# Value products of two units in one block, with two score banks and four maxima banks, in a causal attention

### Which function is being tuned?

```python
q = jnp.einsum(...)   # B=4, S=1024, 16 heads x 16; k, v: 4 heads, repeated 4 times
scores = jnp.einsum('bqhd,bkhd->bhqk', q, k) * scale
scores = jnp.where(causal[None, None], scores, jnp.finfo(scores.dtype).min)
probs = jax.nn.softmax(scores, axis=-1)
attn = jnp.einsum('bhqk,bkhd->bqhd', probs, v).reshape(B, S, NH * HD)
```

### What was edited?

The value products of two neighbouring units are issued as one block of eight matmul pairs, at every eighth slot instead of every fourth, six blocks per step instead of twelve. The first unit of a block keeps its distance of two units behind the scores, the second has one. One PSUM bank goes from the scores to the maxima: two for the scores, four for the maxima.

```diff
--- before.py
+++ after.py
@@ -1108,12 +1108,13 @@
 MAX2 = [(h, i, c) for first in (True, False) for h in range(GROUP) for i, c in MAXU if (i < BANK // P) == first]
 LAG2 = 10
 RING2 = 16
-TRAIL = 2
+TRAIL = 1
+PV_UNITS2 = 2
 MAX_START = 6
 TAKE2 = (24, 8)
 HALF_MAX = (16, NU2)
 TURN_SLOTS = (MAX_START + 20, MAX_START + 3)
-SCORE_BANKS, MAX_BANKS = 3, 3
+SCORE_BANKS, MAX_BANKS = 2, 4
 STACKS_HELD = 3
 ZERO_ROWS, ZERO_FIRST = 4, 2
 ZERO_STEPS = TOK // (P * ZERO_ROWS)
@@ -1349,19 +1350,24 @@
                 pe.matmul(SC[k % SCORE_BANKS][:, a:], K[q][0:STACK + 2, j * P:(j + 1) * P], Q[q][0:STACK + 2, c, h, a:],
                           start=True, stop=True).then_inc(s["scores_ready"], 1)
 
-            def output(n2, p2, unit):
-
-                c, j = UNITS[unit]
-                a = first_col(c, j)
-                if j == 0:
-
-                    pe.wait_ge(s["OT_copied"], n2 * 2 + c + 2)
-                pe.wait_ge(s["exp_done"], n2 * NU2 + (unit + 1) * GROUP + SCORE_BANKS)
-                if is_diag(c, j):
-                    pe.wait_ge(s["masked"], n2 * (GROUP * ST_N) + (j + 1) * GROUP)
-                for h in range(GROUP):
-                    pe.matmul(O[32 * h:32 * h + 32, a:], V[p2][:, j, :], probs[(unit * GROUP + h) % RING2][:, a:],
-                              start=(j == 0), stop=(j == (c + 1) * 4 - 1)).then_inc(s["pv_done"], 1)
+            def output(n2, p2, last):
+
+                units = range(last + 1 - PV_UNITS2, last + 1)
+                for unit in units:
+                    c, j = UNITS[unit]
+                    if j == 0:
+
+                        pe.wait_ge(s["OT_copied"], n2 * 2 + c + 2)
+                pe.wait_ge(s["exp_done"], n2 * NU2 + (last + 1) * GROUP + SCORE_BANKS)
+                masks = [j for c, j in (UNITS[unit] for unit in units) if is_diag(c, j)]
+                if masks:
+                    pe.wait_ge(s["masked"], n2 * (GROUP * ST_N) + (masks[-1] + 1) * GROUP)
+                for unit in units:
+                    c, j = UNITS[unit]
+                    a = first_col(c, j)
+                    for h in range(GROUP):
+                        pe.matmul(O[32 * h:32 * h + 32, a:], V[p2][:, j, :], probs[(unit * GROUP + h) % RING2][:, a:],
+                                  start=(j == 0), stop=(j == (c + 1) * 4 - 1)).then_inc(s["pv_done"], 1)
 
             def turn_out(n, c):
                 pe.wait_ge(s["OT_copied"], n * 2 + c + 3)
@@ -1393,7 +1399,7 @@
             def step(n1, n2, n3, p):
                 for k in range(NU2):
                     unit = k // GROUP - TRAIL
-                    last_head = k % GROUP == GROUP - 1
+                    last_head = k % GROUP == GROUP - 1 and unit % PV_UNITS2 == PV_UNITS2 - 1
                     if n2 is not None and k > 0:
                         scores(n2, k)
                     if n3 is not None and last_head and unit < 0:
```

### Where does the old version spend its time?

How to read it: one execution, slowest core, us unless ns; L and a number is a source line. 1 busy time by engine, 2 the same in 40 slices (tenths; PEclk the granted TensorE clock), 3 DMA queues, 4 the chain that set the end, 5 groups by cost and what they waited for, 6 DMA issues and landing times. The chain is left out here.

```text
span 2555.5 us, 43427 instructions
## 1 busy us (share of the span) xinstructions
PE 2249.7 (88%) x12472; PEld 1437.2 (56%) x12472; DVE 1691.0 (66%) x4493; ACT 1411.2 (55%) x3180; POOL 1084.6 (42%) x1796
## 2 busy tenths in 40 slices
PE   4899999999999999999983669999999757999992
PEld 2666667666676666766651323333333645888881
DVE  6777773677737777377618868898987375444444
ACT  3666663666636666366525836676767443333333
POOL 0254552544525544255532713333322105666664
PEclk7999999999999999999996969999999867999996
DMA  2011010111101110011102642232220532333334
GB/s 95 18 27 31 20 31 15 30 28 24 27 16 30 28 30 20 15 31 31 31 18 108 250 108 63 64 63 63 47 54 20 187 121 57 51 52 52 52 53 142
DMA packets 195029, 140.60 MB, mean 55 GB/s; under 512 B 138000, under 2 KB 170384, under 8 KB 193648
## 3 DMA queue, kind: packets, MB, share of 16 engines
q1 hardware_dynamic: 178896, 119.14, 16.7%
q0 software_dynamic: 15904, 18.70, 4.7%
HBM read 66.54 MB, written 43.19 MB: 43 GB/s over the span
## 5 line engine op out<-in xcount | busy, mean ns | idle before, releaser
L294 POOL TENSOR_TENSOR a_A<-a_A,a_P 128x512 f32<-128x512 f32 (+3 forms) x320 | 306.8, 959 | 279.2 <-PE a_O L633 268.4
L1259 ACT ACTIVATE b_P<-b_SC 128x512 f32<-128x512 f32 (+3 forms) x768 | 327.7, 494 | 169.2 <-PE b_SC L1349 165.4
L463 ACT ACTIVATE a_P<-a_SC 128x512 f32<-128x512 f32 (+3 forms) x640 | 292.1, 469 | 172.7 <-PE a_SC L616 166.3
L521 DVE CUSTOM_DVE_ANT_0 a_MX<-a_MX,a_causal 128x128 f32<-128x128 f32 (+3 forms) x512 | 248.3, 501 | 149.1 <-PE a_MX L689 143.6
L333 POOL TENSOR_SCALAR_AFFINE_SELECT a_P<-a_P 128x128 f32<-128x128 f32 x448 | 169.5, 384 | 337.1 <-ACT a_P L463 332.9
L1189 POOL TENSOR_SCALAR_AFFINE_SELECT b_P<-b_P 128x128 f32<-128x128 f32 x512 | 146.3, 292 | 363.2 <-ACT b_P L1259 352.4
L615 PE MATMUL a_SC<-a_QR,a_KR 128*128 128x512 f32 (+3 forms) x768 | 295.2, 388 | 5.7 <-DMA a_QS<-a_minusT 3.4
L689 PE MATMUL a_MX<-a_KR,a_QR 128*128 128x512 f32 (+3 forms) x768 | 270.5, 361 | 27.4 <-DVE a_peak L521 24.1
L1385 PE MATMUL b_MX<-b_K,b_Q 96*128 96x512 bf16 (+3 forms) x768 | 252.0, 340 | 38.4 <-DMA b_Q<-stack_rows 23.7
L1297 DVE CUSTOM_DVE_ANT_0 b_MX<-b_MX,b_causal 128x128 f32<-128x128 f32 (+3 forms) x512 | 244.4, 503 | 31.8 <-PE b_MX L1385 29.6
L616 PE MATMUL a_SC<-a_QS,a_KS 65*128 65x512 f32 (+3 forms) x768 | 264.6, 348 | 0.0
(11 more groups left out here) (274 smaller groups left out, 4466.0 us busy)
## 6 DMA issues: line engine op xcount, KB each, us to landing
stack_rows<-p_stk SPq DMA_DIRECT2D x32, 640.0 KB, 3.4
a_inv<-inv_rows SPq DMA_DIRECT2D x128, 128.0 KB, 3.0
a_W<-in_w_pair SPq DMA_DIRECT2D x34, 384.0 KB, 3.7
W<-in_w SPq DMA_DIRECT2D x8, 1024.0 KB, 7.8
n_x<-in_x SPq DMA_DIRECT2D x4, 1024.0 KB, 9.1
a_fold<-a_total SPq DMA_DIRECT2D x256, 1.0 KB, 1.8
p_x<-in_x SPq DMA_DIRECT2D x4, 1024.0 KB, 8.8
done_rows<-b_zeros SPq DMA_DIRECT2D x8, 512.0 KB, 4.2
```

Source lines behind the costliest of these rows:

```text
L294: eng.tensor_tensor(acc[h][c][:, a:], acc[h][c][:, a:], buffer(n, h)[:, a:], ALU.add).then_inc(added[h], 1)
L463: act.activation(buffer(n, h)[:, a:], SC[h][:, a:], ACT.Exp, scale=DH1 ** -0.5).then_inc(s["exp_done"], 1)
L521: dve.tensor_tensor_reduce(MX[c % MAX_BANKS1][:, 0:w], MX[c % MAX_BANKS1][:, 0:w], causal[:, BANK - w:], 1.0, 3 * NEG, ALU.add, ALU.max, p ...
L1259: act.activation(probs[k % RING2][:, a:], SC[k % SCORE_BANKS][:, a:], ACT.Exp, scale=DH2 ** -0.5).then_inc(s["exp_done"], 1)
```

### How long did it take before?

| what | value |
|---|---|
| median of three runs | 2559.64 us |
| profiled execution, own time / span | 2557.21 / 2555.5 us |
| TensorE busy (matmuls) | 2249.7 us, 88% |
| VectorE busy | 1691.0 us, 66% |
| ScalarE busy | 1411.2 us, 55% |
| GpSimd busy | 1084.6 us, 42% |

### Did it help?

Run time went up by 1.5%.

The changed kernel takes 2591.73 us (median of four runs, 2589.82 to 2600.67) against 2555.43 us for the kernel before, measured beside it: a ratio of 1.0154 by all runs (the two medians alone give 1.0142), 95% interval 1.0134 to 1.0175. It is slower by 36 us.

A forecast was written before the change was run, and what follows sets the result against it. TensorE, 96% busy, was taken to bound the kernel; +5.0 - 1.5 - 0.8 = +2.7 us a step over 16 steps gave +43 us, shaded to +40: 2599 us, range 2550 to 2640.

The forecast's parts named there:

- ScalarE, at 0.71 busy: Second attention: ScalarE has room at 0.71 busy, but idles during most of a block, then faces eight slots on two score banks.
- eight slots in a row on two banks: Runs of eight slots: the last six pay, 0.8 to 1.0 us a run at 512 columns, 4.5 us a step.
- The cycle of a bank: Score bank: score 0.38, exponential 0.605, wake-ups with weight load 0.15 to 0.25; about 1.2 us for two slots.
- ScalarE's two copies of the outputs: Output copies on ScalarE in each step: no longer hidden, adding 0.5 us.
- The six saved block overheads: Value products: twelve blocks become six, saving 0.10 us ahead of and about 0.15 us inside each, 1.5 us a step.
- VectorE's waits: Maxima in each step: four banks take away part of roughly 1 us of waits for VectorE, 0.8 us in the sum.
- Sixteen equal steps: Second attention: a steady rhythm of sixteen steps of 30 us, each losing 2.7 us, +43 us in all.

### Why was the prediction right on direction and size, and which of its steps missed?

The main cause of the outcome: with two score banks a bank's cycle (score written, exponential taken, next score released) is longer than the two slots that TensorE leaves for it. It takes 1.07 us; two 512-wide slots of a score and a maximum take 0.87 us. Taking one bank from the scores and giving it to the maxima, with the value products unit by unit as before, made the kernel 30 us slower (2586.59 us, ratio 1.0120). Leaving out the exponential for the last 128 columns of the wider tiles, 0.11 us each, gave the changed kernel back 22 of its 36 us, while the kernel before, with the same shortening, gained nothing that can be measured; exponentials of at most 256 columns gave back 31 us.

- **That ScalarE, at 0.71 busy, would become what TensorE waits for: right.** The waits of score weight loads for ScalarE rose from 44 to 104 us in 300 us of the trace. The Trainium skill, page "Perfetto Trace Analysis", section Optimization Strategy, says that a gap repeating on the engine that should be saturated can mean that there isn't enough SBUF or PSUM for the next tile. Here the trace agrees: a gap of 0.2 us in every second slot (1.07 against 0.87), at a busy share of ScalarE that did not rise.
- **That the cost comes with eight slots in a row on two banks: only in part.** The forecast put the cost on the long runs that the joined blocks make. With two score banks and runs of four slots, as the blocks were before, 30 of the 36 us were already lost; joining the blocks on top of that made the runs longer and the blocks shorter by nearly the same, about 5 us in all (2586.59 to 2591.73), with intervals that overlap.
- **The cycle of a bank, given as about 1.2 us: too long.** The estimate had 0.15 to 0.25 us for the wake-ups and the weight load. Measured are 0.39 (score) + 0.03 + 0.605 + 0.05 = 1.07 us, so 0.54 us a slot and not 0.6. With the last six slots of six runs paying 0.11 us each that is 4.0 us a step and not 4.5. The table below bears this out: the runs grew by 4.4 us a step with the output copies, where the sum had 5.0.
- **ScalarE's two copies of the outputs, no longer hidden, 0.5 us a step: about right, from one of the two.** Around the copy in the 512-wide run the next score came 0.98 us after the one before it, where the two distances there were 0.57 and 0.55 us in the kernel before. At the copy in the 256-wide run it was 0.69 us, against 0.72.
- **The six saved block overheads, 0.25 us each or 1.5 us a step: right at the blocks, and no gain in the time.** A block of two 512-wide units takes 1.86 us against twice 1.00, and one switch of 0.10 us is gone. Joining the blocks alone, with three banks for the scores and three for the maxima, saved 1.7 us a step there; but its runs grew by 3.2 us, in which the scores hardly waited for ScalarE and the maxima waited more for VectorE, and it was 19.6 us slower (2575.75 us). With the exponentials cut to 256 columns the changed kernel was only level with the kernel before cut in the same way (29.7 and 29.8 us in most steps). That the waits for VectorE took up the gain is argued from the lists of waits, not shown by a run.
- **VectorE's waits, 0.8 us a step taken away by the fourth maxima bank: right as to the waits** (52 to 6 us in 300 us); with the banks moved alone the distances across the blocks shrank by 1.1 us a step, which fits, though no run sets this part apart. The joined blocks need the bank: without it the waits for VectorE rose to 81 us. At equal pace, with exponentials of at most 256 columns, they were 20 us with four maxima banks and joined blocks, 55 with three and single blocks. This is the likely reason why the two halves of the change don't add: joined blocks alone +20 us, banks alone +30 us, both +36 us.
- **Sixteen equal steps: wrong.** From the first to the last reduction of the peaks the loop lost 26.6 us, 1.7 us a step on average. The last step, without maxima, lost 8.9 us of the whole, partly to the clock, which the prediction took for constant. Three blocks of value products there took 3.28, 2.63 and 1.51 us where they take 1.92, 1.71 and 0.86 at 2.4 GHz, 2.9 us in this execution. With the blocks joined alone this step was 1.5 us longer than before, with the banks moved alone 3.9 us, and in both the granted clock stayed at 1.00 through it. The Trainium skill, page "TensorE: Matmul & The Clock Gate", section "A second HAM failure mode: psum-queue depth-cycling", tells of a kernel whose clock swings because TensorE pauses briefly as it cycles through PSUM banks. This trace differs in the steady part: from 1530 to 2000 us the granted clock is 1.00 in spite of a pause in every second slot. It agrees in the last step, where TensorE had two scores in 1.08 us and no maxima; but with the banks moved alone the last step had two scores in 1.08 us too, in runs of four, and the clock stayed at 1.00.

The terms can be read off the starts of the scores in the timelines, in steps without a disturbance (us a step). "Runs" adds up the distances between two scores with no value products between them, "blocks" the other distances:

| kernel | step | runs | blocks | change in the runs | change at the blocks |
|---|---|---|---|---|---|
| before | 29.9 | 14.06 | 15.80 | | |
| changed | 31.9 | 20.73 | 11.17 | +4.4 | -2.4 |
| blocks joined alone | 31.4 | 19.55 | 11.87 | +3.2 | -1.7 |
| banks moved alone | 31.7 | 17.03 | 14.72 | +3.0 | -1.1 |

With joined blocks six more distances of a step lie in the runs. At the average distances of the kernel before, these are worth 2.26 us, so its own sums would then be 16.32 and 13.54, and the changes are counted from there. The forecast had +5.0 and -2.3.

In the settled steps, then, the account was right in kind and the saving right in size, and the cost was put too high: 2.7 us a step forecast, 2.0 in most steps. The last step, which was priced like any other, lost 8.9 us. That the 40 us of the forecast come so close to the 36 us measured is partly luck, since these two errors offset each other.

### What carries over to other kernels?

Count banks by time: what one bank needs from the start of its matmul to its release (here 0.39 + 0.03 + 0.605 + 0.05 us) over the producer's pitch (0.43 us) is 2.5, so three banks were needed and two were not enough, although the consumer was busy for only 71% of the time. Joining blocks of other work on the producer saves their fixed part, but it also doubles the run in which the producer is faster than its consumers, and that run draws on the same banks; look at what both consumers' banks can bridge before giving one away. And price the last round of a pipeline by itself, since it has neither the filler work nor always the clock of the others.

### What did the runs show of the hardware that I had not expected?

- The hand-over between TensorE and ScalarE through semaphores costs little: 0.03 us from the end of the score to the exponential's start, 0.05 us from the exponential's end to the next weight load, which itself shows no further delay ahead of the matmul.
- Exponentials of 512 columns take 0.605 us each, yet four in a row take 2.06 us in the kernel before (first start to last end): they overlap, one starting every (2.06 - 0.605) / 3 = 0.485 us. A bank is held for the 0.605 us, throughput goes by the 0.485 us.
- The clock gate can close in a pipeline's last step alone: 1.00 for 470 us, then 0.79 and 0.56 in stretches of 8 and 10 us of the changed kernel, after TensorE had issued two scores per 1.08 us and no maxima. With the joined blocks alone or the banks alone it stayed at 1.00 in that step.
